# Expert tiles of a transformer layer started beside the last two steps of its attention stage

### What does this kernel compute?

```python
x = x + xattn(layernorm(x), ctx, ctx, ...)   # 32 blocks of 128 tokens, 256 wide, 4 heads
x = x + ffn(layernorm(x), router_w, w1, w2)

# in ffn: 8 experts, the best two of each token
probs = softmax(einsum('nc,ec->ne', xf, router_w))
top_w, top_i = top_k(probs, 2); top_w = top_w / sum(top_w)
h = gelu(einsum('nc,ech->enh', xf, w1))      # 256 -> 1024, exact gelu
y = einsum('enh,ehc->enc', h, w2)            # 1024 -> 256
out = einsum('ne,enc->nc', comb, y)          # comb: top_w at top_i, else 0
```

### What was edited?

There are now two tables. One is built in step 7 from the counts of the first six groups and lists 41 full tiles; the other, built in step 9, lists the remaining 30 by expert again. Sixteen tiles run interleaved in quarters with steps 8 and 9 (eight in each), the rest in the loop afterwards. For this, tiles get PSUM banks and SBUF beside those of the attention stage: all transposes, of both stages, share one bank (two before), the values of an attention group take two banks for the first two blocks (one before), and a tile's output product runs during the next tile. ScalarE loads keys and contexts from step 7 on and switches its function table between exponential and GELU in steps 8 and 9; DMA issues on SP, x1 stores and scatters are placed anew. The core of the diff:

```diff
+BEATS = {8: 8, 9: 8}
+
+STAGES = {7: (0, 41), 9: (41, TILES)}
+U = sum(BEATS.values())
...
+        yo = [sb(f"yo{i}", [P, D])[:, :] for i in range(OUT)]
...
-        T0, T1, K0, K1, D0, D1, UB, SB = bank
-        TB, KB, DB = [T0, T1], [K0, K1], [D0, D1]
-        VB = [UB, UB, K0, K1]
+        TB, K0, K1, H0, H1, Y0, Y1, SB = bank
+        KB, DB, HB, YB = [K0, K1], [H0, H1], [H0, H1], [Y0, Y1]
+
+        def v_bank(g, b):
+
+            return ([Y0, Y1] if g < min(BEATS) else [SB, SB])[b] if b < 2 else KB[b - 2]
+
+        VO = 192
...
+        def first_beat(T):
+            return sum(v for t, v in BEATS.items() if t < T)
+
+        def quarters(T, part, lo, hi):
+
+            n = 4 * BEATS.get(T, 0)
+            q0 = 4 * first_beat(T)
+            for q in range(q0 + n * lo // 32, q0 + n * hi // 32):
+                i = q // 4
+                part(q % 4, i, i % RING, i % OUT, i // RING)
...
+            def load_tiles(T):
+
+                j0, j1 = STAGES[T]
+                listed = T - 1
+                sp.wait_ge(s_tab, 1 + sorted(STAGES).index(T))
+                if j0 == 0:
+                    for p in range(2):
+                        sp.wait_ge(s_wo[p], 16 * NE // 2)
+                    for i in range(RING):
+                        load_weights(i, i, 0)
+                for p in range(2):
+                    sp.wait_ge(s_sc[p], 16 * (2 * G * ((listed + 1 - p) // 2) + 1))
+                if j1 == TILES:
+                    sp.wait_ge(s_pad, 16 * NE)
+                for i in range(j0, j1):
+                    load_rows(i, i % RING, i // RING)
+                    if i >= RING:
+                        load_weights(i, i % RING, i // RING)
...
+            def turn_bank(*readers):
+                for r in turned[0] or ():
+                    after(pe, *r)
+                turned[0] = readers
+                return TB
...
+            def counts(g):
+
+                pe.wait_ge(s_cum, g + 1)
+                pe.wait_ge(s_sa, g + 1)
+                pe.matmul(CN, ones_h, msk[(g + 1) % 2][:, 0, :], start=True, stop=True).then_inc(s_cnt, 1)
...
+            def part(s, i, k, o, it):
+                prev = (i - 1, (k - 1) % RING, (o - 1) % OUT, it - (k == 0))
+                if s == 0:
+                    hidden(i, k, it, 0)
+                    if not (isinstance(i, int) and i == TILES - 1):
+                        tile_turn(i + 1, (k + 1) % RING, it + (k + 1) // RING)
+                elif s == 1 and not (isinstance(i, int) and i == 0):
+                    output(*prev, 0)
+                elif s == 2:
+                    hidden(i, k, it, 1)
+                elif s == 3 and not (isinstance(i, int) and i == 0):
+                    output(*prev, 1)
...
                     gates(n)
                 if t is not None:
                     scores(t, 1)
+                if T == min(BEATS):
+                    tile_turn(0, 0, 0)
+                quarters(T, part, 0, 1)
+                if t is not None:
                     values(t, 0)
+                quarters(T, part, 1, 3)
                 if n is not None:
                     cumsum(n)
+                quarters(T, part, 3, 5)
                 if t is not None:
                     values(t, 1)
...
             def step(T, k, n, t, m, l):
+                if T in BEATS and first_beat(T) > 0 and (t is not None or l is not None):
+                    act.preload_act_table_set("natural_log_exp_and_others")
...
                     turned(n, 0)
-                    turned(n, 1)
                 if t is not None:
                     decay(t, 2)
...
                 if n is not None:
+                    turned(n, 1)
+                if l is not None and T in BEATS:
+                    router_exp(l)
+                if n is not None:
                     log_sigmoid(n)
+                if T in BEATS:
+                    act.preload_act_table_set("gelu_and_others")
+                quarters(T, part, 0, 2)
                 if t is not None:
                     values(t, 0)
+                quarters(T, part, 2, 6)
+                if t is not None:
...
+            def tile_list(T):
+                j0, j1 = STAGES[T]
+                n = j1 - j0
+                last = j1 == TILES
+                q_b = cst[:, C_TILE:C_TILE + n]
+                dve.wait_ge(s_cnt, 1 + sorted(STAGES).index(T))
...
+                dve.wait_ge(s_nc, 1 + sorted(STAGES).index(T))
+
+                thr = C_THR if last else C_THR + 1
+                link(dve.tensor_tensor(te3[:, :, :], ncnt[:, :].unsqueeze(2).to_broadcast([P, NE, NB]),
+                                       cst[:, thr:thr + NB].unsqueeze(1).to_broadcast([P, NE, NB]),
+                                       ALU.is_gt if last else ALU.is_ge))
+                link(dve.reduce_sum(te[:, :], te3[:, :, :], AX.X))
+                link(dve.tensor_tensor(av[:, :], te[:, :], done[:, 0:NE], ALU.subtract))
+                link(dve.tensor_tensor_scan(ctl[:, :], av[:, :], av[:, :], 0.0, ALU.add, ALU.bypass))
...
+                link(dve.scalar_tensor_tensor(ad2[:, j0:j1], adr[:, j0:j1], done[:, 0:1], q_b, ALU.add, ALU.add))
+                link(dve.tensor_scalar(etab[:, j0:j1], idr[:, j0:j1], float(NE - 1), None, ALU.min))
+                link(dve.tensor_scalar(adr[:, j0:j1], ad2[:, j0:j1], float(SPARE // P), float(P), ALU.min, ALU.mult))
...
+                    link(dve.tensor_scalar(mc[:, 1:NE + 1], ctl[:, :], float(n), None, ALU.min))
+                    link(dve.tensor_tensor(taken[:, :], mc[:, 1:NE + 1], mc[:, 0:NE], ALU.subtract))
+                    link(dve.tensor_tensor(done[:, 0:NE], done[:, 0:NE], taken[:, :], ALU.add))
+                    link(dve.scalar_tensor_tensor(dd33[:, :], done[:, 1:NE + 1], float(REGION // P), done[:, 0:NE],
+                                                  ALU.add, ALU.subtract))
...
+            def add(i, o):
+                if isinstance(i, int):
...
+                        pool.wait_ge(s_sc[1], 16)
+                pool.wait_ge(s_yo, i + 1)
+                pool.wait_ge(s_cw, i + 1)
+                if not (isinstance(i, int) and i == 0):
+                    pool.wait_ge(s_oa, 16 * i)
+                    apart(pool, s_apart["pool"])
+                pool.indirect_dma_start(
+                    out=out[:, :], out_offset=bass.IndirectOffsetOnAxis(ap=dst[o][:, 0:1], axis=0),
+                    in_=yo[o], in_offset=None, compute_op=ALU.add).then_inc(s_oa, 16)
```

More of the change, by code:

```diff
@@ L274, in build @@
         s_x1 = sem("x1_ready")
-        s_x1o = sem("x1_stored")
+        s_x1o = [sem(f"x1_stored{g}") for g in range(NG)]
         s_bn2 = sem("x1_stats")
@@ L333, in groups, with rest, tile @@
                 step(t, *(group(t + i) for i in (2, 1, 0, -1, -2)))
[L335 to L342, removed]
+        def first_beat(T):
[6 more added lines that the diff above has]
+                part(q % 4, i, i % RING, i % OUT, i // RING)
+        def rest(eng, part):
+            def tile(i, j, it):
+                for q in range(4):
+                    part(q, i, (U + j) % RING, (U + j) % OUT, it)
+            n = (TILES - 1 - U) // OUT
+            with eng.Fori(0, n) as r:
                 for j in range(OUT):
-                    tile(*spot(j, it))
-            for j in range(TILES % OUT):
-                tile(*spot(j, TILES // OUT))
+                    tile(U + OUT * r + j, j, (U + j) // RING + OUT // RING * r)
+            for i in range(U + OUT * n, TILES):
+                tile(i, i - U, i // RING)
         block = stack.enter_context(nc.Block())
@@ L399, in _ @@
             load_w(1)
[L401 to L415, removed]
             def load_rows(i, k, it):
@@ L434, in load_weights @@
                         n = 2 * W1 // PIECES
[L435 to L453, removed]
+                        at_ = slice((half * PIECES + part) * n, (half * PIECES + part + 1) * n)
+                        sp.dma_start(wring[:, k, at_], w_e[:, at_], cond=need).then_inc(s_loaded[k], 16)
+            def load_tiles(T):
[15 more added lines that the diff above has]
+                        load_weights(i, i % RING, i // RING)
@@ new lines, in step @@
+            def step(T, k, n, t, m, l):
+                if k is not None and k > 1:
+                    if T < min(STAGES):
+                        load_k(k)
+                        load_c(k)
+                    if k + 1 < NG and T < min(STAGES) - 1:
+                        load_x(k + 1)
+                    if T == min(STAGES) - 1:
+                        for g in range(k + 1, NG):
+                            load_x(g)
+                for e in SPLIT.get(T - 1, ()):
+                    store_w(e)
+                    if e + 2 < NE:
+                        load_w(e + 2)
+                if l is not None and T <= min(STAGES):
+                    store_x1(l)
+                if T - 1 in STAGES:
+                    load_tiles(T - 1)
@@ L454, in _ @@
+            groups(step)
+            load_tiles(max(STAGES))
```

(239 more changed lines are left out.)

316 lines of the change are left out of this document (141 added, 175 removed).

### What does the profiler show before the change?

One profiled execution on the slowest core, in us unless ns is written; L12 is line 12 of the kernel. 1 busy time (PEld: TensorE's weight loads), 2 busy tenths in 40 slices (PEclk: granted clock), 3 DMA queues, 4 the chain that ended last, 5 costly groups with the idle time before them and its releaser, 6 DMA issues.

```text
span 731.4 us, 18331 instructions
## 1 busy us (share of the span) xinstructions
PE 633.8 (87%) x5871; PEld 512.0 (70%) x5879; DVE 402.1 (55%) x1118; ACT 299.1 (41%) x582; POOL 255.7 (35%) x192
## 2 busy tenths in 40 slices
PE   2799999999999643049999999999999999999993
PEld 2587787787878543038877777787778777877872
DVE  1448676676776756024555555555545555555551
ACT  2434634526163310014444544444444444444441
POOL 0213135565573666202223222223132232231332
PEclk9955655555555655559999999999999999999998
DMA  9685486573832523852583765934938639349331
GB/s 319 255 317 217 172 284 228 195 265 111 288 129 86 220 72 108 249 207 46 152 278 57 245 186 110 328 51 85 353 51 262 170 54 353 81 103 335 51 45 22
DMA packets 58964, 130.52 MB, mean 178 GB/s; under 512 B 6384, under 2 KB 38384, under 8 KB 57904
## 3 DMA queue, kind: packets, MB, share of 16 engines
q1 hardware_dynamic: 44384, 110.91, 42.6%
q0 software_dynamic: 13392, 18.10, 13.9%
q10 hardware_dynamic: 1152, 1.07, 0.4%
HBM read 188.49 MB, written 40.13 MB: 313 GB/s over the span
## 4 chain that ended last, share of the span: by engine, by line
PE 77%; DMA 6%; issue 4%; DVE 4%; POOL 3%; ACT 3%; ACTq 2%; SPq 1%; POOLq 0%; DVEq 0%
PE bank L664 15%; PE bank L650 9%; PE bank L652 8%; PE bank L651 8%; PE bank L666 8%; PE bank L485 7%; PE bank L542 6%; PE bank L527 4%; PE bank L512 3%; PE bank L634 2%; PE bank L567 2%; DMA out<-ct,dst 2%; PE bank L473 2%; POOL rows L1282 2%; PE bank L557 1%
## 5 line engine op out<-in xcount | busy, mean ns | idle before, releaser
L650 PE MATMUL bank<-dt,wring 128*128 128x128 f16 x1136 | 199.0, 220 | 2.6 <-DVE dt L1201 1.9
L651 PE MATMUL bank<-dt,wring 128*128 128x128 f16 x1136 | 199.0, 220 | 0.0
L652 PE MATMUL bank<-dt,wring 128*128 128x128 f16 x1136 | 199.0, 220 | 0.0
L664 PE MATMUL bank<-wring,ct 128*128 128x512 f16 x568 | 192.3, 379 | 0.9 <-DVE ct L1217 0.7
L1217 DVE TENSOR_TENSOR ct<-dt,ct 128x512 f16<-128x512 f32 x142 | 98.3, 692 | 142.3 <-PE bank L666 92.6
L814 ACT ACTIVATE dt<-bank 128x512 f32<-128x512 f32 x142 | 84.8, 597 | 217.0 <-PE bank L652 206.7
L666 PE MATMUL bank<-wring,ct 128*128 128x256 f16 x568 | 154.8, 273 | 0.0
L1318 POOL DMA_INDIRECT out<-ct,dst x48 | 75.9, 1580 | 213.1 <-DMA out<-ct,dst 82.2
L650 PEld LDWEIGHTS bank<-dt,wring 128*128 128x128 f16 x1136 | 111.5, 98 | 27.3 <-issue 16.8
L651 PEld LDWEIGHTS bank<-dt,wring 128*128 128x128 f16 x1136 | 111.5, 98 | 0.9
L652 PEld LDWEIGHTS bank<-dt,wring 128*128 128x128 f16 x1136 | 111.6, 98 | 0.0
(11 more groups left out here) (139 smaller groups left out, 859.0 us busy)
## 6 DMA issues: line engine op xcount, KB each, us to landing
wring<-wsplit SPq DMA_DIRECT2D x284, 512.0 KB
wring<-in_w SPq DMA_DIRECT2D x16, 1024.0 KB, 11.4
xrow<-rows SPq DMA_DIRECT2D x71, 130.0 KB
wsplit<-wring SPq DMA_DIRECT2D x4, 2048.0 KB, 8.0
wsplit<-wcv SPq DMA_DIRECT2D x4, 2048.0 KB
xa<-in_x SPq DMA_DIRECT2D x8, 512.0 KB, 7.4
kT<-in_ctx_t SPq DMA_DIRECT2D x8, 512.0 KB, 7.0
ctn<-in_ctx SPq DMA_DIRECT2D x8, 512.0 KB, 6.6
```

The source lines that it names most:

```text
L650: pe.matmul(o, hi, xT[k][:, c, :], start=(c == 0), stop=False)
L651: pe.matmul(o, hi, xT[k][:, CK + c, :], start=False, stop=False)
L652: mm = pe.matmul(o, lo, xT[k][:, c, :], start=False, stop=(c == CK - 1))
L664: pe.matmul(YP[k][:, 0:2 * D], gh[a][:, m4, :], wring[:, k, w:w + 2 * D], start=(a == 0 and m4 == 0), stop=False, skip_group_check=True)
```

### How long did it take before?

| | before |
|---|---|
| median of 3 runs (lowest to highest) | 726.36 us (722.77 to 736.46) |
| the profiled execution, its span | 733.27 us, 731.4 us |
| busy: TensorE, VectorE, ScalarE, GpSimd | 633.8, 402.1, 299.1, 255.7 us |
| granted TensorE clock, mean | 0.816 of full speed |
| DMA | 130.52 MB, mean 178 GB/s |

### What did the forecast say?

It took a chain to bound the kernel where the change acts, with TensorE the limit on both sides. Terms 24 - 5 - 7 - 6 gave 6 us won: 719 us, between 697 and 742.

### Faster or slower?

New time over old: 1.1123, so slower.

The changed kernel takes 808.77 us (804.52 to 815.52, ten runs) against 730.71 us (ten runs) for the kernel before; the ratio is 1.1123, with a 95% interval of 1.1069 to 1.1178. The profiled execution spans 802.7 us, 71.3 us more than before.

A forecast was written before the change was run, and what follows sets the result against it.

The forecast's parts named there:

- the first tile 24 us earlier: Between attention stage and tiles: the first tile, transposed at 320.44 us before, would come near 296.
- 18 us given back: Losses set against the earlier first tile: 5 us drain work between tiles, 7 us in step 9, 6 us weight loads.
- The loads: Second list: about 24 more tiles load 2 MB, 6.3 us a tile against 5.56, costing about 6 us after the lead.
- The lead: Weight loads running two tiles ahead would take the lead of two tiles off 24 times 0.7 us.
- The bank: Attention steps: TensorE waits for evictions from the shared transpose bank, 6 us added to a table expected near 268 us.
- The step from the finished table to the first tile: Start of the tiles: 26.6 us before, perhaps 22 without the pad rows.
- The mixed tiles: Router turns, logits and ranks between tiles, about 5 us; step 9's router chain, exponential, table loads and second table, about 7.
- The rival in the forecast, 745 us: Second list's loads saturate DMA, adds fall behind, attention steps lose 2 us each; slower by over 2% had chance 0.18.
- the wait between the stages would shrink: Between last attention work (261.46 us) and first tile (320.44): an earlier table and 22 us after it bring the tile near 296.

### Why was the prediction wrong?

The change starts the first sixteen tiles beside the last two steps of the attention stage; they are called mixed tiles here. The forecast was 719 us: the first tile 24 us earlier, 18 us given back (from 726.36 us this sum gives 720). The kernel took 808.77 us. **The main cause is that sorting the tiles by expert twice loads nearly every expert's weights twice:** with the loads of the second list left out the kernel took 770.41 us, 38.4 us less. The second largest is the one transpose bank: with two banks in the attention steps again it took 781.24 us, 27.5 us less. With both undone it took 737.69 us, 1.0126 times the kernel before (0.9993 to 1.026), so these two make up 71.1 of the 78.1 us lost. What then remains, an earlier first tile and slower tiles behind it, nearly cancels.

- **The loads were seen but mis-sized; this term failed most.** The forecast took 24 extra loads of 2 MB, 6.3 us each under a tile of 5.56 us, and subtracted 11 us because loads run two tiles ahead: 6 us in all. The count was right: DMA moved 48.4 MB more, 23 loads. Measured, a load takes 6.9 us when loads follow one another (48.6 MB of weights in 160 us) and a tile without them 5.5 us. An estimate from these is 24 times 1.4 us, 34 us, close to the 38.4 measured. The lead seems to have been worth nothing: the DMA engines were full from about 565 us on, before the second list's first output add at 612 us, with one dip at 652 to 660, and 600 to 700 us held 1020 matmuls against 1186 before. That the lead was used up by then is read from this, not tested.

- **The bank was seen too, and cost over four times as much.** The forecast was 6 us over all attention steps. In 210 to 240 us TensorE was busy 28.71 us before, 25.91 us after, and 29.22 us with two banks. Up to 286 us TensorE waited 25.7 us for ScalarE to empty the bank. The last products of the attention stage started 21.0 us later than before; with two banks they started within 1 us of before. So the first tile came at 307.25 us instead of the forecast 296, and with two banks at 288.0. The step from the finished table to the first tile was right, 22.7 us measured for 22 forecast: it was the table that came late, at 284.6 us for 274.

- **The mixed tiles lost 33 us, not 12.** The forecast had 5 us for the products of the attention stage's last two steps and 7 for routers, tables and function loads. The first sixteen tiles took 127.2 us from the first output add to the seventeenth, against 94.1 before. Of that, bursts of eight row scatters on GpSimd are part: spreading them, three quarters of a tile apart, brought it to 110.0 us and the kernel to 797.1. The trace shows another piece, untried: ScalarE issues eight stores of pad rows (they fill each expert's last tile) from 416.3 to 424.5 us in one go, the GELU behind them starts 8.9 us late, TensorE idles 6.6 us, and the granted clock is 0.50, its lower level, in 427 to 430 us as it resumes. Weight loads are at most some 5 us of it: with no load after the first three tiles these tiles still took 122.0 us.

- **The rival in the forecast, 745 us, named the right links and priced them too low.** It had the second list's loads fill the DMA engines for its whole length, and they did (0.99 busy in 580 to 740 us), and it had 2 us lost to the one bank in each attention step, where 27.5 us over eight steps are about 3.4 each. It also had the output adds, one after another, fall behind the tiles. They do, and the last chain of the profile consists of them, but little of the tile rate hangs on them: with the adds in two independent chains the kernel took 790.45 us, with 1043 matmuls in the window instead of 1020. What the adds cost is mostly the tail: 26.7 us from the last tile's transposes to the last add, and 14.7 with two chains. Behind them the loads set nearly the same rate.

- **Right:** that the wait between the stages would shrink. From the last products of the attention stage to the first tile it went from 59.0 to 24.8 us. But even with the two main costs undone, when the first tile came 38.9 us earlier, the mixed tiles took 31.5 us of it back and the tiles after them 12.0. The 12.0 fits the first list's own loads: with one bank, output adds 16 to 70 took 308.2 us without the second list's loads and 296.8 without either list's, against 296.6 before.

The Trainium skill, page "DMA: Bandwidth & Descriptors", section "Issuing engines are not separate DMA queues", says that transfers from all issuing engines run on the same 16 DMA engines and interleave. The trace agrees: beside the loads, in 598 to 640 us, an output add took 5.3 to 8.0 us to land, and 3.7 to 3.8 us at the end of the run, where there were none.

### What carries over to other kernels?

Before splitting a sorted list to start it earlier, count the bytes that each sort key loads, and divide them by the rate seen while loads follow one another: here a load of 2.1 MB then took 6.9 us, and 23 more of them cost 38.4 us. The mean of the run says little: the kernel before moved 178 GB/s, and the engines were full all the same once nearly every tile loaded. Where one shared buffer stands in a loop, price its wait per step and multiply it by the steps that all else waits for: here 27.5 us over eight steps. When the last chain names one link (here the adds), take that link away before believing it: the next limit may be just behind it.

### What did the runs show of the hardware?

Where GpSimd issued row scatters in a row, TensorE had gaps: up to 1.2 us each stood between matmuls that waited for nothing in the profile, from the middle of a run of eight scatters 1.3 us apart (and two output adds among them) to 0.7 us after the last of these instructions ended. They were there also with no weight loads, when the DMA engines were busy for 0.35 of 330 to 340 us and 0.30 of 340 to 350, so it isn't a matter of full DMA engines. In this stretch they went away when the same scatters were spread three quarters of a tile apart, and the kernel took 797.1 us instead of 808.77. After these gaps the granted clock was 0.52 in 340 to 350 us (near 1.2 GHz), so a gap costs more than its length; with the scatters spread it stayed at 1.00. What holds TensorE up in them is open. One reading is that its instructions came late; no run shows it.

The Trainium skill, page "Runtime: NRT & Kernel Launch", section "Instruction fetch mechanics", says that a long program streams its instructions and that the cost is mostly hidden. If these gaps are late instructions, which no run here shows, this would be a case where it was not.
